# The guard of the head norms as a row maximum over pairs, and the residual ahead of the cosine multiplication

## What was changed

Two things change on VectorE. The guard of the head norms, a `tensor_scalar` with maximum 1e-24 on 16 sums per partition, becomes a `reduce_max` over pairs: a new tile `sums` holds each sum beside a constant 1e-24 that is written once at the start. And the residual, two additions of 64 x 128, stands ahead of `rotate` in every step, no longer behind `rotated_rest` in three of four.

```diff
+        sums = sb("sums", [128, 16, 2])
...
             def sum_squares(t):
                 n = num(t)
                 dve.wait_ge(sq_done, n + 1)
-                V.reduce_sum(nrm[:, 0, :], sq.rearrange("p (g d) -> p g d", d=DH), AX).then_inc(ss_done, 1)
+                V.reduce_sum(sums[:, :, 0:1], sq.rearrange("p (g d) -> p g d", d=DH), AX).then_inc(ss_done, 1)
                 dve.wait_ge(ss_done, n + 1)
                 if not isinstance(t[1], int) or n:
                     dve.wait_ge(lnq_done, n)
-                V.tensor_scalar(nrm[:, 1, :], nrm[:, 0, :], 1e-24, None, ALU.max).then_inc(ssc_done, 1)
+                V.reduce_max(nrm[:, 1, :], sums[:, :, :], AX).then_inc(ssc_done, 1)
...
                 if t2 is not None:
                     row_max(t2, 0)
                     row_max(t2, 1)
-                if mlp_due:
+                if t4 is not None:
                     residual(t4)
                 if t1 is not None:
                     rotate(t1)
...
                 if t1 is not None:
                     rotated_rest(t1)
-                if t4 is not None and not mlp_due:
-                    residual(t4)
                 if t2 is not None:
                     reciprocal(t2)
...
             V.memset(cc[:, 0:1], 1e-5)
+            V.memset(sums[:, :, 1:2], 1e-24)
```

## The program it belongs to

```python
q = l2norm(q) * qs                 # t / clip(||t||, 1e-12), per head
k = l2norm(k) * ksc
q, k = rotary_xpos(q, k)           # t*cos*scale + rotate_half(t)*sin*scale
o = local_attention(q, k, v)       # softmax over the own and the former window
x = x + o @ wo                     # the residual
h = shift_token(x)
h = layernorm(h) * lg + lb
x = x + (a * gelu(g)) @ w2 + b2    # a, g = split(h @ w1 + b1)
...
x = x + 0.5 * ffn(layernorm(x))    # two layers as above
x = x + attn(layernorm(x))
x = x + 0.5 * ffn(layernorm(x))
```

## Baseline

| | |
|---|---|
| median of 3 runs | 1094.06 us (1086.57 to 1094.88) |
| profiled execution, its own time | 1090.64 us |
| span of the profile | 1088.8 us |
| TensorE busy | 947.2 us (87%) |
| TensorE weight loads | 643.3 us (59%) |
| VectorE busy | 822.3 us (76%) |
| ScalarE busy | 675.2 us (62%) |
| GpSimd busy | 468.9 us (43%) |
| granted TensorE clock, mean | 0.951 |
| VectorE's reciprocal of 8 values per partition, mean of 64 | 0.202 us |

### Its profile

One profiled execution on the slowest core, in us unless ns is written; L12 is line 12 of the kernel. 1 busy time (PEld: TensorE's weight loads), 2 busy tenths in 40 slices (PEclk: granted clock), 3 DMA queues, 4 the chain that ended last, 5 costly groups with the idle time before them and its releaser, 6 DMA issues. The chain is left out here.

```text
span 1088.8 us, 23352 instructions
## 1 busy us (share of the span) xinstructions
PE 947.2 (87%) x8135; PEld 643.3 (59%) x8135; DVE 822.3 (76%) x1365; ACT 675.2 (62%) x1839; POOL 468.9 (43%) x483
## 2 busy tenths in 40 slices
PE   6678999989999997788989977889999998999975
PEld 3566667676766765334545534676766767676652
DVE  4788878797888975586777825887887979788752
ACT  3457776667777665335655554667777666777743
POOL 3456345553734433032342243573645435374510
PEclk8889999999999998869999988899999999999998
DMA  7000110010001002010202010010001001000110
GB/s 223 22 20 22 24 24 19 19 31 21 21 20 29 19 19 72 26 59 32 89 2 90 3 59 10 21 30 20 19 19 29 21 21 31 20 19 19 29 30 20
DMA packets 30475, 36.03 MB, mean 33 GB/s; under 512 B 5527, under 2 KB 21191, under 8 KB 30407
## 3 DMA queue, kind: packets, MB, share of 16 engines
q1 hardware_dynamic: 28935, 34.62, 12.1%
q10 hardware_dynamic: 1152, 0.52, 0.2%
q0 software_dynamic: 320, 0.01, 0.0%
HBM read 7.68 MB, written 1.05 MB: 8 GB/s over the span
## 5 line engine op out<-in xcount | busy, mean ns | idle before, releaser
L1055 ACT ACTIVATE arena<-PS,arena 128x128 f32<-128x128 f32 x512 | 179.8, 377 | 143.8 <-DVE arena L1338 143.8
L1692 POOL TENSOR_TENSOR arena<-arena,sinT 128x512 f32<-128x512 f32 x128 | 179.0, 1419 | 183.7 <-DVE arena L1295 183.7
L1711 POOL TENSOR_TENSOR arena<-arena 128x1024 f32<-128x1024 f32 x64 | 121.8, 1904 | 77.3 <-DVE arena L1346 77.3
L622 PE MATMUL PS<-arena 128*64 128x128 f32 x1024 | 128.6, 280 | 18.4 <-DVE arena L1330 17.3
L622 PEld LDWEIGHTS PS<-arena 128*64 128x64 f32 x1024 | 114.1, 140 | 48.5 <-issue 44.2
L624 PE MATMUL PS<-arena 128*64 128x128 f32 x1024 | 129.8, 282 | 0.0
L1705 POOL TENSOR_TENSOR arena<-arena 128x256 f32<-128x256 f32 x64 | 63.4, 991 | 151.2 <-DVE arena L1309 148.4
L624 PEld LDWEIGHTS PS<-arena 128*64 128x64 f32 x1024 | 114.1, 140 | 0.0
L1055 ACT ACTIVATION_READ_ACCUMULATOR arena<-PS,arena 128x1 f32 x512 | 110.5, 216 | 0.0
L599 PE MATMUL PS<-C,arena 128*128 128x128 f32 x512 | 70.3, 282 | 34.4 <-POOL arena L1705 21.7
L580 PE MATMUL PS<-wqkv_s,h_in 128*128 128x512 f32 x192 | 89.8, 468 | 11.8 <-DVE h_in L1277 8.1
(11 more groups left out here) (154 smaller groups left out, 2094.9 us busy)
## 6 DMA issues: line engine op xcount, KB each, us to landing
arena<-arena SPq DMA_DIRECT2D x128, 128.0 KB, 2.3
arena<-nsq SPq DMA_DIRECT2D x72, 128.0 KB
arena<-in_L_ffn_wqkv_dram SPq DMA_DIRECT2D x4, 768.0 KB, 5.7
out_dram<-arena SPq DMA_DIRECT2D x4, 256.0 KB, 2.8
arena<-constants_dram SPq DMA_DIRECT2D x1, 768.0 KB, 6.9
arena<-arena SPq DMA_DIRECT2D x48, 4.0 KB, 1.7
w_s<-in_L_ffn_w_dram SPq DMA_DIRECT2D x1, 682.0 KB, 8.5
arena<-in_L_attn_x_dram ACTq DMA_DIRECT2D x8, 64.0 KB, 3.3
```

Of the source, the lines that this page charges most:

```text
L622: mm(o[0:64].rearrange("p (a c) -> p a c", a=2), qz[:, h, 0:64], split, start=False, stop=h % 4 == 3)
L1055: last = A(p_s[:, k, h, :], sc_ps[:, h * 128:(h + 1) * 128], ACT.Exp, bias=nmax[:, k, h:h + 1], accum_out=den[:, k, h:h + 1])
L1692: last = P.tensor_tensor(rs[:, 512 * c:512 * c + 512].rearrange("p (h a d) -> p h a d", h=HEADS, a=2), swapped, sinT[:, L % 2, j, c, :].re ...
L1711: P.tensor_tensor(p_s[:, k, :, :], p_s[:, k, :, :], rden[:, k, :].rearrange("p (h o) -> p h o", o=1).broadcast_to((128, HEADS, 128)), ALU. ...
```

## On the chip

The edit cost 0.67% of the run time.

The changed kernel took 1100.71 us (median of 15 runs, 1095.55 to 1105.86) against 1093.11 us of the kernel before beside it. The ratio is 1.0067, with a 95% interval of 1.0038 to 1.0096: slower by about 7 us. The profiled execution took 1099.2 us, with a span of 1097.4 us and a mean granted clock of 0.956. VectorE is busy 803.1 us (73%), 19.2 us less than before; TensorE 941.2 us (86%); GpSimd 440.0 us (40%), 28.9 us less.

What follows compares the result with a forecast made beforehand. The prediction took the layer stages as a ring of engines where no engine alone sets a step. The guard's minus 10 us plus the residual's 13 us gave 1097 us; it predicted 1096 us, range 1081 to 1112.

Steps and rivals of the forecast that it cites:

- The residual costs the first step about 0.6 us, 10 us in all: VectorE's residual, put before the cosine multiplication, ends the rotation 0.9 us later; 0.6 us reach TensorE, 16 x 0.6 = 10 us.
- In the second and third steps GpSimd hides most of it, 3 us: In two other steps of four, GpSimd's own part ends late enough to hide most of the residual's delay, leaving 3 us.
- The clamp waits for GpSimd, and a reduction doesn't: VectorE's guard, 576 ns on average, waits for GpSimd's multiplication; a reduction at 0.2 us returns about 24 us of VectorE's time.
- 8 to 12 us of that are gained: Of VectorE's 24 us, 8 to 12 us count, by freeing the copy the scores need, where TensorE waited 17.3 us.
- where the forecast looked: TensorE's wait for the copy that the scores need, 17.3 us in the whole kernel before.
- the next normalisation is behind ScalarE's evictions in any case: On the ring, the inverse norms stay behind ScalarE's evictions even with a faster guard; only the copy is freed.
- Minus 10 plus 13: The sum of the guard's gain, 10 us, and the residual's cost, 13 us: 1097 us, no change that counts.
- the way to a larger loss: The rotation is late by 0.6 us in all 48 changed steps: 29 us less the 10 gained, giving 1113 us.

## Looking back

### Why the prediction was right, and where its terms were off

The kernel became 0.67% slower (interval 0.38 to 0.96%), 1100.71 us. The main cause is the residual in front of the cosine multiplication in the first of every four steps. It makes VectorE wait for the projection and then add for 0.6 us before the cosine multiplication starts, TensorE's transposes wait 0.69 us for the rest of the rotation, and the time from VectorE's fourth normalisation of q and k to the next first one grows from 15.85 to 16.60 us. Putting the residual there, on top of the new guard, cost 11.5 us (1086.37 to 1097.89 us); taking it out of the first steps alone made the changed kernel 14 us faster (1086.82 us).

The time lay 5 us above the forecast of 1096 us (whose sum says 1097), inside a range 31 us wide. The cost of the first steps was foreseen for the right reason. That the total came so near is in part luck: the gain came by another way than forecast, and the two terms don't add up as the sum has them.

**The residual costs the first step about 0.6 us, 10 us in all.** Right. The forecast took it from two rows of the kernel before: the rest of the rotation ended 0.3 us ahead of the transposes, and the residual would put it 0.9 us later. In the changed kernel the cosine multiplication began 0.97 us later, 0.75 us reached the step, and 11.5 us were measured. In the changed kernel the steps of the passes hold 9.1 us against the kernel before, and the drain behind the last normalisation, in which the pipeline empties, grew by 3.1 us (58.6 to 61.7 us), which the forecast had left out.

**In the second and third steps GpSimd hides most of it, 3 us.** Right in size, wrong in the reason. By the medians it cost 0.4 us on top of the new guard when the first steps were left as before (1086.37 to 1086.82), 2.8 us when they weren't (1097.89 to 1100.71), neither clear of the noise; by the times between successive normalisations in the profiles it cost 4.3 and 4.1 us, 0.1 to 0.2 us per step. But GpSimd's part did not stand still and hide the delay; it became shorter. With the residual behind, VectorE's cosine multiplication fell on GpSimd's sine multiplication, and the rest of the rotation on GpSimd's quarter: the two halves of the sine took 3.50 us and the quarter 1.50 us. With the residual in front they took 2.52 and 0.73 us, and it was the cosine multiplication that became longer (1.64 us against 1.32). After the change VectorE's rest ended last there, not GpSimd's quarter.

**The clamp waits for GpSimd, and a reduction doesn't.** Right. The clamp of 16 values ended 0.03 us behind GpSimd's multiplication and took 576 ns on average, but 0.17 to 0.18 us in the 17 steps in which GpSimd was idle beside it; the row maximum took 185 to 189 ns in all 64 steps, also amid GpSimd's multiplications. That gave 25 us of VectorE's time, where 24 were forecast. The Trainium skill, in "SBUF — State Buffer", section "SBUF: two separate sides", says that VectorE and GpSimd share a pair of ports as an exclusive lock, for VectorE's instructions in a two-port mode, or with two inputs from SBUF against a GpSimd instruction that reads SBUF, and in "VectorE: DVE Perf Modes", section "The perf-mode tier table", that a reduction has only the plain mode. The trace agrees with the lock: the clamp's 0.89 us against 0.17 us where GpSimd was idle, the 186 ns of the reduction everywhere, and the cosine multiplication, with two inputs from SBUF, at 1.22 us alone and 2.29 us beside the sine. Which mode an instruction ran in, no trace here shows.

**8 to 12 us of that are gained.** This is the term that failed, by its path more than by its size. Alone, the guard gave 7.7 us (ratio 0.9932, interval 0.9903 to 0.9961, which is 4 to 11 us), a little under the forecast. But it wasn't gained where the forecast looked: TensorE's wait for the copy fell from 17.3 to 3.9 us, but its wait for GpSimd's quarter rose from 21.7 to 35.0 us. The gain came in steps in which VectorE had no gap: one such step of 10.09 us held a single wait of 0.17 us, and such steps came down to 9.71 to 9.90 us. In those steps VectorE's cosine multiplication, stretched beside GpSimd's sine, also fell from 2.29 to 1.3 us; what of the gain is the guard's own 0.7 us and what is that stays open. The forecast said that the next normalisation is behind ScalarE's evictions in any case; in 26 of 64 steps VectorE began it without a wait. In the steps where it did wait for ScalarE, as the forecast said, the guard brought little: about 0.1 us at most, save in one step where the clamp had waited for a memset of GpSimd (13.39 to 12.13 us).

**Minus 10 plus 13.** The two terms were added as if each kept its worth beside the other. They didn't: with the residual in front, the guard is worth nothing that could be measured (1100.5 us with the clamp, 1100.71 us with the reduction, each at a ratio of 1.0067 to the kernel before). With the late rotation the transposes come late, VectorE waits for ScalarE ahead of the normalisation (0.38 us in a step with the clamp still in place, 30.5 us in the whole kernel), and what the guard frees only makes that wait longer (38.9 us with both changes). So put first, the residual cost 6.4 us and the guard gave nothing; put second, it cost 14.3 us on top of the guard's 7.7 us gained, against the 13 and 10 forecast. Either way the net was 7 us where the forecast had 3. The share of steps where the delay would reach the end, a first step in four, was read right, and it kept the forecast from 1113 us, the way to a larger loss in which all 48 steps would have paid.

### What to carry to other kernels

Before moving an instruction ahead of another in an engine's list, look step by step at who waits for the second: here some 0.9 us put in front cost 0.75 us in the steps where GpSimd had been waiting 7 us for the second instruction, and 0.1 to 0.2 us in those where GpSimd still worked beside it. Two changes on one engine shouldn't be added by their separate prices; a gain taken from a gap-free list can be gone once the other change puts a wait into that list. A tiny instruction with a duration far over its size, whose end falls on another engine's end, is likely a wait in disguise, and another form of the same operation can be free of it.

### What was not expected of the hardware

The lock between VectorE and GpSimd, seen as duration and not as idle time, gave the kernel before two rhythms with the same instructions: if GpSimd's sine multiplication was stretched (3.51 us for both halves against 2.50 us) a second step took 9.71 us, and if VectorE's cosine multiplication was (2.29 against 1.22 us) it took 10.09 us. So a small shift of one engine's list can change the other's durations: putting the residual in front, with nothing else changed, took 17.4 us off GpSimd's 128 sine multiplications (179.0 to 161.6 us), and the new guard alone added 11.9 us to them (190.9 us), without any change to what GpSimd computes.
